# Cross attention and expert FFN on one core: the rows of each score operand pair spread over the partitions by DMA

### What is the reference?

```python
x = x + xattn(layernorm(x), ctx, ctx)        # (8, 256, 128), H = 16, Dh = 8
x = x + ffn(layernorm(x))                    # 2 shared + 16 routed experts of width 64

def xattn(Q, K, V):
    q, k, v = heads(Q @ Wq.T + bq), heads(K @ Wk.T + bk), heads(V @ Wv.T + bv)
    A = einsum("bhqd,bhkd->bhqk", q, k) / sqrt(8)
    w = softmax(where(causal, A, -inf))
    return merge(einsum("bhqk,bhkd->bhqd", w, v)) @ Wo.T + bo
```

### Which lines change?

In `operands`, the destination of each pair's DMA. Before, pair n went to the eight neighbouring partitions 8n to 8n+7. Now its eight rows lie four partitions apart and begin at n // 2, plus 64 for odd n: pairs 0, 2, 4 take partitions 0, 4, ..., 28; 1, 5, ..., 29; 2, 6, ..., 30; pairs 1, 3, 5 the same plus 64. Both operands of a matmul are laid out by the same transfer, so the products are the same. All other rows are zero as before.

```diff
                 def pairs(*which):
                     for n in which:
                         a, b = PAIRS[n]
-                        sp.dma_start(qk_op[side][DH * n:DH * n + DH, heads, :, :], qk[rows, a:b + 1:b - a, :])\
+                        row = n // 2 + 64 * (n % 2)
+                        sp.dma_start(qk_op[side][row:row + 32:4, heads, :, :], qk[rows, a:b + 1:b - a, :])\
                             .then_inc(op_in[half], 16)
```

### What does the profiler show before the change?

One profiled execution on the slowest core, in us unless ns is written; L12 is line 12 of the kernel. 1 busy time (PEld: TensorE's weight loads), 2 busy tenths in 40 slices (PEclk: granted clock), 3 DMA queues, 4 the chain that ended last, 5 costly groups with the idle time before them and its releaser, 6 DMA issues.

```text
span 238.7 us, 4896 instructions
## 1 busy us (share of the span) xinstructions
PE 191.6 (80%) x1610; PEld 140.3 (59%) x1610; DVE 170.1 (71%) x456; ACT 142.9 (60%) x276; POOL 96.9 (41%) x178
## 2 busy tenths in 40 slices
PE   0716587959779969969969789887978998999992
PEld 0404475636547747737647567545757876788771
DVE  4595979609738957959949969524878758877781
ACT  2270255726537667657647666886693896676760
POOL 5886018916335675676537446671302100000000
PEclk9999999989979979999999999999997999999999
DMA  5546654860661661563562540010000001010011
GB/s 126 149 53 74 89 83 66 209 148 17 77 68 35 76 74 36 70 70 49 79 69 52 69 85 4 4 27 5 22 3 1 3 1 45 0 44 0 0 45 44
DMA packets 23735, 12.97 MB, mean 54 GB/s; under 512 B 4696, under 2 KB 23400, under 8 KB 23712
## 3 DMA queue, kind: packets, MB, share of 16 engines
q1 hardware_dynamic: 23040, 12.52, 32.0%
q10 hardware_dynamic: 576, 0.13, 0.3%
q0 software_dynamic: 96, 0.03, 0.1%
HBM read 3.86 MB, written 1.05 MB: 21 GB/s over the span
## 4 chain that ended last, share of the span: by engine, by line
PE 47%; DMA 20%; SPq 13%; issue 6%; ACT 5%; DVE 5%; POOL 2%; POOLq 0%; DVEq 0%; ACTq 0%
DMA sb_qk_op<-sb_qk 14%; SPq L327 10%; PE psum L954 4%; PE psum L936 4%; PE psum L913 4%; PE psum L873 3%; PE psum L870 3%; PE psum L871 3%; PE psum L855 3%; PE psum L856 3%; PE psum L857 3%; DMA sb_bo<-in_bo 3%; DMA sb_ctx<-in_ctx_t 2%; PE psum L910 2%; PE psum L862 2%
## 5 line engine op out<-in xcount | busy, mean ns | idle before, releaser
L764 DVE TENSOR_REDUCE sb_mx<-psum 128x2 f32<-128x512 f32 (+1 forms) x96 | 63.7, 681 | 28.7 <-PE psum L913 15.2
L576 ACT ACTIVATE sb_probs<-psum 128x512 f32<-128x512 f32 x96 | 55.7, 604 | 32.0 <-PE psum L936 30.9
L421 POOL TENSOR_SCALAR_AFFINE_SELECT sb_probs<-sb_probs 128x256 f32<-128x256 f32 (+1 forms) x96 | 45.9, 490 | 52.0 <-ACT sb_probs L576 51.3
L910 PE MATMUL psum<-sb_fut,sb_id_b 128*128 128x256 bf16 x64 | 18.5, 289 | 23.0 <-DMA sb_qk_op<-sb_qk 15.5
L520 ACT ACTIVATE sb_probs<-psum 128x512 f32<-128x512 f32 x36 | 21.5, 600 | 13.6 <-PE psum L857 13.5
L655 DVE TENSOR_TENSOR sb_probs<-sb_probs,psum 128x512 f32<-128x512 f32 x32 | 21.9, 683 | 10.3 <-ACT sb_probs L520 10.1
L913 PE MATMUL psum<-sb_qk_op 96*128 96x256 bf16 x128 | 26.2, 288 | 0.0
L936 PE MATMUL psum<-sb_qk_op 128*128 128x256 bf16 x128 | 25.0, 278 | 0.9 <-ACT sb_probs L576 0.7
L662 DVE TENSOR_TENSOR sb_hid_l<-sb_probs,sb_hid_h 128x512 fp32r<-128x512 f32 x36 | 24.7, 685 | 0.3
L526 ACT CAST sb_hid_h<-sb_probs 128x512 fp32r<-128x512 f32 x36 | 22.2, 616 | 2.9 <-DVE sb_probs L655 2.9
L910 PEld LDWEIGHTS psum<-sb_fut,sb_id_b 128*128 128x128 bf16 x64 | 6.9, 108 | 27.7 <-DMA sb_qk_op<-sb_qk 16.6
(11 more groups left out here) (114 smaller groups left out, 397.3 us busy)
## 6 DMA issues: line engine op xcount, KB each, us to landing
sb_qk_op<-sb_qk SPq DMA_DIRECT2D x96, 64.0 KB
sb_ctx<-in_ctx_t SPq DMA_DIRECT2D x8, 128.0 KB, 5.3
sb_num<-sb_o_raw SPq DMA_DIRECT2D x8, 128.0 KB, 2.6
out<-sb_o_raw SPq DMA_DIRECT2D x4, 256.0 KB, 2.3
sb_x<-in_x SPq DMA_DIRECT2D x3, 256.0 KB, 4.1
sb_up_f<-in_rup_t SPq DMA_DIRECT2D x1, 512.0 KB, 4.1
sb_dn_f<-in_rdown SPq DMA_DIRECT2D x1, 512.0 KB, 4.8
sb_x<-in_x SPq DMA_DIRECT2D x2, 128.0 KB, 3.3
```

Of the source, the lines that this page charges most:

```text
L421: nc.gpsimd.affine_select(out=v, in_=v, compare_op=ALU.is_ge, fill=0.0, base=0, pattern=[[0, v.shape[1]], [1, P]], channel_multiplier=-1). ...
L576: nc.scalar.activation(probs[g][:, u * BANK:(u + 1) * BANK], psum[:, BANK_S + n % SB, :], ACT.Exp, scale=float(DH) ** -0.5).then_inc(s_exp, 1)
L764: nc.vector.tensor_reduce(dst, src, AX, ALU.max).then_inc(m_max, 1)
L910: mm(v[:, :, P:2 * P], id_b[:, :], fut[:, :].unsqueeze(1).to_broadcast([P, 2, P]), start=True, stop=False, skip_group_check=True)
```

### How fast was the old version?

| | us |
|---|---|
| median of 3 runs | 240.59 |
| lowest, highest | 238.61, 240.87 |
| the profiled execution | 240.5 |
| its span, first to last instruction | 238.7 |
| busy: PE, PEld, DVE, ACT, POOL | 191.6, 140.3, 170.1, 142.9, 96.9 |

### What was expected?

Prediction: rounds wait for six operand transfers, queued by slow writes, to land. First rounds 7.1, rounds 4 to 7 8.8, clock 3.0, less 3.0 charged for L411: 15.9 us, forecast 225 us, eight-in-ten range 218 to 236.

### Faster or slower?

Run time went down by 6.4%.

| | before | after |
|---|---|---|
| median, us | 240.06 (4 runs, 238.61 to 240.87) | 224.57 (4 runs, 223.97 to 225.18) |
| span of the profiled execution, us | 238.7 | 223.0 |
| mean granted TensorE clock | 0.971 | 0.985 |

After over before is 0.936, 95% interval 0.930 to 0.942: 15.5 us less, where 15.9 had been summed.

The account below looks back on a forecast made before the run.

Parts of the forecast that it names:

- The mechanism: Operand transfers: writes to eight neighbours share two ports, about 52 GB/s; spread rows hold 109, landing 3.1 us earlier.
- the rival of no change: Operand transfers: eight partitions or their engines, not ports, set the 52 GB/s, so time stays 240.5 us; chance 0.12.
- the slower rival: SP's operand issues: the four-partition step makes each dearer, at 1.5 us each some 255 us in all; chance 0.05.
- the fastest operand transfer: Landing of 64 KB to 8 neighbouring partitions, said to need 3.1 us, against 2.1 for `num`.
- twice the bytes, 1.0 us less: `num`, 128 KB to 128 partitions, lands 1.0 us sooner than 64 KB to 8 neighbours, so the destination costs.
- the upper bound of the latency: Operand landing after the change: at most the 3.1 us of a lone transfer to neighbours; 2.3 was taken.
- the two arguments for the destination: Operand writes limit: the rate falls from 109 to 52 GB/s with the same reads, and `num` lands sooner.
- waits for nothing PE does: SP's queue before round 2: issues from 24.16, last at 27.5, landing at 29.8 instead of 32.6; round 2 2.9 us earlier.
- the sum: Whole kernel: 7.1 + 8.8 + 3.0 - 3.0 = 15.9 us less, span 222.8, time rounded to 225.
- the 3.0 us of the sum: Rounds 4 and 5: clock at 2.4 GHz throughout once idle time goes, 1.5 us less PE busy time in each.
- 1.5 us a round was charged: Ends of rounds 4 and 5: DVE waits at L772 behind POOL's L411, catches up 0.75 us; loss 1.5 us each.
- The bounds: Total 219 to 231 us; L411's charge between 0 and twice 1.5 us more, besides latency, context and clock.

Follow-up runs that it names:

- the probe: Kernel with only 64 KB SBUF-to-SBUF transfers in sets of six, destination layouts varied; two rows 1 or 32 apart 23 and 24 GB/s, 4 or 64 apart 43.

### Why was the prediction right, and where it was not?

**The mechanism** held. The destination's ports limited the transfers, and neither an engine nor a partition; the rival of no change is rejected by the probe. The landing after the last issue was 2.17 us, taken as 2.3; the issue on SP did not become dearer (0.62 us as before), so the slower rival fell too. One of its sources was misread, though. The 3.1 us of the earlier trace rows is not "the fastest operand transfer": the tile's landings are those of two other transfers into it, 16 KB of ones to two partitions, issued by POOL, as the page's part 6 says:

```profile
sb_qk_op<-sb_ones_b POOLq DMA_DIRECT2D x2, 16.0 KB, 5.1
```

The profile has no such figure for the 96 operand transfers, only the steps of the chain. So "twice the bytes, 1.0 us less" compared nothing, the upper bound of the latency had no source, and of the two arguments for the destination only that of the rates stood. That 2.3 came close to 2.17 owes something to luck; `num`'s 2.1 was the sound part of it. The write rate before was read rightly as the cause, but 52 GB/s was one of the lowest microseconds of a set (in round 6 its middle has 59 to 80); the probe has 57 to 60. By the 8.8 us from first issue to last landing, less the some 1.5 us that 2.17 leaves beside a transfer's own 0.66, six transfers took 7.3 us, an estimate of 54 GB/s. The rate after was taken as 109 GB/s, that of one transfer's first 0.6 us; five stretches of some 2 us in rounds 4 to 6 have 97 to 108, which is what SP's issues supply, so what the writes alone would allow was never needed.

**Rounds 1 to 3.** Round 2 was to start at 29.8 and started at 28.86. The step that was off is the 24.16 at which that part of SP's queue, which "waits for nothing PE does", starts its six issues: it was taken as fixed, but one issue ahead of it, of a small table, had taken 1.43 us and takes 0.43 after. SP's timeline of before, and of after:

```profile
21.61 1.43 SPq L363 DMA_DIRECT2D sb_hrow<-in_head_rows  x1
```
```profile
21.56 0.43 SPq L364 DMA_DIRECT2D sb_hrow<-in_head_rows  x1
```

Why that issue was long isn't shown directly. But the other kernels in which operand transfers still go to blocks have such an issue in this row of small tables too (1.65, 1.08 and 0.68 us), and in the ones with all rows spread every issue of the row takes 0.42 to 0.45: that it stood against a queue full of operand transfers fits all of them. Round 3 started at 41.3 (41.6 by the sum), and the context's matmul ran at 46.29 instead of 51.00: 4.7 us, taken as 4.5. Round 4 started at 60.4 instead of the summed 59.9. The wait for the context stayed, as forecast, and round 3's mean clock fell from 0.92 to 0.82, which makes PE busy 1.1 us longer there; the sum had left this share unchanged. With the same wait the clock stayed at 1.00 in another execution, so this half microsecond need not be the change's:

```profile
46.29 1.22 PE L978 MATMUL psum<-sb_ctx,sb_wk 128*128 128x256 f32 x2 [2.71 <-DMA sb_ctx<-in_ctx_t]
```

**Rounds 4 to 7.** Rounds 4 and 7 came out at PE's time, as forecast, and the clock is 1.00 in all four; in rounds 4 and 5 that takes 1.6 and 1.5 us off PE's busy time, the 3.0 us of the sum. DVE's wait for POOL was to be 3.2 us in rounds 5 and 6 and is 2.91 in round 5. But its price was mis-sized: 1.5 us a round was charged, and the rounds are 2.3 longer than their neighbours. I had reckoned that DVE only hands on what it can't catch up, through PE's three banks. PE waits for the same DVE instruction directly, at the transpose of its result in unit 3, and PE has nothing left over with which to catch up:

```profile
80.44 0.79 DVE L773 TENSOR_SCALAR sb_xn<-sb_x,sb_mv,sb_rs 128x128 f32<-128x128 f32 x2 [2.91 <-POOL sb_rs L445]
```
```profile
81.28 0.44 PE L1004 MATMUL psum<-sb_id_f,sb_xn 128*128 128x128 f32 x2 [1.63 <-DVE sb_xn L773]
```

A further 0.69 us per round stands at L967. The bounds had held this size.

**Behind round 8** 100.7 us were carried over unchanged and 99.4 measured. The profile before has a mean clock of 0.98 behind 151.60, this one 1.00; the work is the same:

```profile
151.60:238.70 87.10, 75.71 (x412) 56.90 (x410) 58.08 (x139) 59.80 (x110) 12.43 (x27) 0.98 0.06 17
```

That 1.3 us was not forecast, and it is not the change's: with the rows spread, this stretch takes 99.4 us at a clock of 1.00 in five profiled executions and 101.0 at 0.97 to 0.98 in four others. It made up for most of the 1.5 us by which round 8 began late (123.6, by the sum 122.1). So part of the closeness of 224.57 to 225 is luck, two errors that cancel.

### What carries over to other kernels?

For a transfer into few partitions, look at which write ports its rows fall on before looking at bytes: eight rows two, four or eight apart moved at the rate of their issue, 98 to 101 GB/s, where eight neighbours reached 57 to 60, at no cost in instructions. Compare the rate at the start of a series with the rate in its middle; where the second is about half the first though the source is the same, as here, suspect the writes and test them by themselves. And when the wait at the head of a round goes, ask what was tied to the end of the round before, and count every engine that waits for it, not only the one in front.

### What did the runs show of the hardware that was not expected?

Partitions 32 apart are as bad a pair for DMA writes as neighbours (24 and 23 GB/s), and 4 apart is as good as 64 apart (43 each). A DVE instruction on 16 elements per partition took 2.19 us instead of 0.17 beside a POOL operation over SBUF and ended 0.03 us after it, as its longer instances beside POOL's other work do (0.42 to 0.65 us in the change): moving work to an idle stretch of POOL is not free for DVE. Idle time of 2.7 to 3.0 us on PE in round 3 went with a mean granted clock of 0.82, 0.82, 0.91 and 1.00 over that round in four executions with the same work in it.
